# A recommendation tower on one Trainium2 core: smaller first tiles, ten pairs for nine, and another order of the first layers

### Which function is being tuned?

```python
e = stack([tbl_m[ids[:, m]] for m in range(32)], axis=1)      # 512 samples x 32 fields x 16, f32
xk = x0 = e
for W in (W0, W1, W2):                                        # W0: 32x32x64, W1 and W2: 32x64x64
    xk = relu(einsum('bmd,bhd,mhk->bkd', x0, xk, W))
    outs.append(sum(xk, axis=2))
h = concatenate([concatenate(outs, axis=1), dense_ctx], axis=1)   # 3*64 + 16
h = maximum(h @ W_top1 + b_top1, 0)                           # 512
h = maximum(h @ W_top2 + b_top2, 0)                           # 256
y = h @ W_top3
```

### What does the change do?

The tile sizes of the nine pairs (16, 24, six of 32, 24 samples) become ten (8, 16, 24, six of 32, 16). The layers up to the fourth pair stand in an order written by hand: layer 2 of the first two pairs comes early, that of the second in two parts, and layer 0 of the fourth pair stands between the third and the last unit of layer 1 of the third. To allow it, the fourth pair's h form goes into bank 0 of `left`. GpSimd takes no products in the first two pairs, and gathers for the third and fourth pair in groups of four, each behind a wait. SyncE stores and loads one half after the other in pairs 1 to 3. From the fourth pair on the order is as before.

```diff
...
-SAMPLES = [16, 24] + [32] * 6 + [24]
+SAMPLES = [8, 16, 24] + [32] * 6 + [16]
...
-GATHERS_FIRST = GATHERS_BEFORE[6]
...
+PARTS = [(0, 0, 0, 1), (1, 0, 0, 4), (0, 1, 0, 1), (2, 0, 0, 4), (1, 1, 0, 4), (0, 2, 0, 1), (2, 1, 0, 2),
+         (1, 2, 0, 3), (0, 3, 0, 1), (1, 2, 3, 4), (2, 1, 2, 4)]
+EVEN = 3
+GATHERS_FIRST = GATHERS_BEFORE[8]
...
-    few = {(1, 0): 0, (1, 1): 2, (2, 5): 4, (2, 6): 6, (2, 7): 6, (2, 8): 4}
+    few = {(1, 0): 0, (2, 0): 0, (1, 1): 0, (2, 1): 0, (1, 2): 2, (2, 6): 4, (2, 7): 6, (2, 8): 6, (2, 9): 4}
...
+VECTOR_AT = {}
+for _n, _p, _first, _end in PARTS:
+    for _k in range(_first, _end):
+        VECTOR_AT[_n, _p, _k] = len(VECTOR_AT)
+SELECTED = [(_n, _p) for _n, _p, _first, _end in PARTS if _n > 0 and _first == 0]
+FORM1 = [(_n, _p) for _n, _p, _first, _end in PARTS if _n > 0 and _first <= 2 < _end]
+COPIED = [(_n, _p) for _n, _p, _first, _end in PARTS if _n == 0 or _first <= 2 < _end]
...
+def h_bank(p):
+    return 0 if p == EVEN else 1
+BANKS = [[(_n, _p) for _n, _p, _first, _end in PARTS
+          if (h_bank(_p) == _bank if _n == 0 else _first == 0 if _bank == 0 else _first <= 2 < _end)]
+         for _bank in range(2)]
...
             for p in range(1, NP):
-                for t in range(2):
-                    store_x0(p, t)
-                for t in range(2):
-                    load_h(p, t)
-                for t in range(2):
-                    load_r0(p, t)
+                if p <= 3:
+                    for t in range(2):
+                        store_x0(p, t)
+                        load_h(p, t)
+                        load_r0(p, t)
+                else:
+                    for t in range(2):
+                        store_x0(p, t)
+                    for t in range(2):
+                        load_h(p, t)
+                    for t in range(2):
+                        load_r0(p, t)
                 for t in range(2):
...
-            pool.wait_ge(selected, 1)
-            for k in range(4):
-                gather(GATHERS_BEFORE[4] + 4 * k, GATHERS_BEFORE[4] + 4 * k + 4)
-                pool.wait_ge(z_vector_used, k + 2)
+            first = GATHERS_BEFORE[4]
+            pool.wait_ge(selected, selections(1, 0))
+            gather(first, first + 4)
+            pool.wait_ge(z_vector_used, VECTOR_AT[1, 0, 1] + 1)
+            gather(first + 4, first + 8)
+            pool.wait_ge(selected, selections(2, 0))
+            gather(first + 8, first + 12)
+            pool.wait_ge(z_vector_used, VECTOR_AT[0, 1, 0] + 1)
+            gather(first + 12, first + 16)
+            pool.wait_ge(selected, selections(1, 1))
+            gather(first + 16, first + 20)
+            pool.wait_ge(z_vector_used, VECTOR_AT[1, 1, 1] + 1)
+            gather(first + 20, first + 24)
+            pool.wait_ge(selected, selections(2, 1))
+            gather(first + 24, first + 28)
             first = GATHERS_FIRST
...
+            for n, p in FORM1:
                 if pool_units(n, p):
                     products(n, p)
                     gather(first, first + 8)
                     first += 8
+                if (n, p) == (1, EVEN - 1):
+                    pool.wait_ge(z_vector_used, VECTOR_AT[1, EVEN - 1, 2] + 1)
+                    gather(first, first + 8)
+                    first += 8
         @block.scalar
         def _(act):
-            def left_free(stage, t):
-                at = STAGE_AT[stage]
-                if at > 0:
-                    act.wait_ge(z_vector_ready, 2 * vector_after(STAGES[at - 1]) - 1 + t)
+            def left_free(bank, stage, t):
+                if bank_read(bank, stage):
+                    act.wait_ge(z_vector_ready, 2 * bank_read(bank, stage) - 1 + t)
             def copy_h(p):
                 for t in range(2):
                     act.wait_ge(h_loaded[t], 16 * (p + 1))
-                    left_free((0, p), t)
+                    left_free(h_bank(p), (0, p), t)
                     h_rows = h_form[:, t, 0:columns(p)]
-                    nc.scalar.activation(left[:, t, 1, 0:columns(p)], h_rows, ACT.Copy).then_inc(left_copied, 1)
+                    nc.scalar.activation(left[:, t, h_bank(p), 0:columns(p)], h_rows, ACT.Copy).then_inc(left_copied, 1)
                     if p > 0:
...
+            load_xj1(2, 0)
+            copy_xj1(2, 0)
+            relu(0, 1)
+            load_xj1(1, 1)
+            copy_xj1(1, 1)
+            relu(2, 0)
+            copy_h(2)
+            relu(1, 1)
+            load_xj1(2, 1)
+            relu(0, 2)
+            load_xj1(1, 2)
+            copy_xj1(1, 2)
+            copy_h(3)
+            copy_xj1(2, 1)
+            relu(0, 3)
+            load_xj1(1, 3)
+            relu(1, 2)
+            load_xj1(2, 2)
+            relu(2, 1)
+            for p in range(EVEN, NP - 1):
                 copy_xj1(1, p)
                 copy_h(p + 1)
                 relu(1, p)
-                if p == 2:
+                if p == EVEN:
                     load_top()
-                if p > 0:
-                    copy_xj1(2, p - 1)
+                copy_xj1(2, p - 1)
                 relu(0, p + 1)
                 load_xj1(1, p + 1)
-                if p > 0:
-                    relu(2, p - 1)
+                relu(2, p - 1)
                 load_xj1(2, p)
...
             products(0, 0, 0)
-            for p in range(NP):
-                for k in range(len(vector_units(1, p))):
-                    products(1, p, k)
-                    if k == 1:
-                        sum_d(0, p)
-                        if p == 1:
-                            sum_d(1, 0)
-                        if p == NP - 1:
-                            sum_d(2, p - 2)
+            all_products(1, 0, [(0, 0)])
+            products(0, 1, 0)
+            all_products(2, 0, [(1, 0)])
+            all_products(1, 1, [(0, 1), (2, 0)])
+            products(0, 2, 0)
+            products(2, 1, 0)
+            products(2, 1, 1)
+            products(1, 2, 0)
+            products(1, 2, 1)
+            sum_d(0, 2)
+            sum_d(1, 1)
+            products(1, 2, 2)
+            products(0, 3, 0)
+            products(1, 2, 3)
+            products(2, 1, 2)
+            products(2, 1, 3)
+            for p in range(EVEN, NP):
+                sums = [(0, p)]
+                if p == EVEN:
+                    sums.append((1, p - 1))
+                if p == NP - 1:
+                    sums.append((2, p - 2))
+                all_products(1, p, sums)
                 if p + 1 < NP:
                     products(0, p + 1, 0)
-                    if p > 1:
-                        sum_d(2, p - 2)
-                if p > 0:
-                    for k in range(len(vector_units(2, p - 1))):
-                        products(2, p - 1, k)
-                        if k == 1:
-                            sum_d(1, p)
+                    sum_d(2, p - 2)
+                all_products(2, p - 1, [(1, p)])
             for k in range(len(vector_units(2, NP - 1))):
                 products(2, NP - 1, k)
...
             vector_unit(0, 0, 0)
             squares(0)
             pe.wait_ge(select_loaded, 16)
             select(1, 0)
-            busy(4)
-            for p in range(NP - 1):
-                layer(1, p, {1: [lambda: select(2, p - 1)]} if p > 0 else {})
+            busy(2)
+            layer(1, 0)
+            select(2, 0)
+            busy(9)
+            vector_unit(0, 1, 0)
+            squares(1)
+            layer(2, 0, {1: [lambda: select(1, 1)]})
+            layer(1, 1)
+            select(2, 1)
+            busy(3)
+            vector_unit(0, 2, 0)
+            squares(2)
+            vector_unit(2, 1, 0)
+            select(1, 2)
+            vector_unit(2, 1, 1)
+            busy(3)
+            vector_unit(1, 2, 0)
+            vector_unit(1, 2, 1)
+            vector_unit(1, 2, 2)
+            pool_part(1, 2)
+            vector_unit(0, 3, 0)
+            squares(3)
+            vector_unit(1, 2, 3, True)
+            vector_unit(2, 1, 2)
+            select(1, 3)
+            vector_unit(2, 1, 3, True)
+            for p in range(EVEN, NP - 1):
+                layer(1, p, {1: [lambda: select(2, p - 1)]})
                 vector_unit(0, p + 1, 0)
                 squares(p + 1)
-                if p > 0:
-                    layer(2, p - 1, {1: [lambda: select(1, p + 1)]})
-                else:
-                    select(1, 1)
-                    busy(6)
+                layer(2, p - 1, {1: [lambda: select(1, p + 1)]})
             last = NP - 1
             layer(1, last, {1: [lambda: select(2, last - 1)]})
             early(0)
...
```

More of the change, by code:

```diff
@@ L38, with vector_count @@
 GATHERED = 4
[L41 to L49, removed]
-GATHERS_FIRST = GATHERS_BEFORE[6]
+def vector_count(n, p):
+    return 1 if n == 0 else 3 + (pool_chunks(n, p) < 4)
+PARTS = [(0, 0, 0, 1), (1, 0, 0, 4), (0, 1, 0, 1), (2, 0, 0, 4), (1, 1, 0, 4), (0, 2, 0, 1), (2, 1, 0, 2),
+         (1, 2, 0, 3), (0, 3, 0, 1), (1, 2, 3, 4), (2, 1, 2, 4)]
+EVEN = 3
```

(91 more changed lines are left out.)

### Where does the old version spend its time?

One profiled execution on the slowest core, in us unless ns is written; L12 is line 12 of the kernel. 1 busy time (PEld: TensorE's weight loads), 2 busy tenths in 40 slices (PEclk: granted clock), 3 DMA queues, 4 the chain that ended last, 5 costly groups with the idle time before them and its releaser, 6 DMA issues.

```text
span 362.3 us, 4006 instructions
## 1 busy us (share of the span) xinstructions
PE 317.1 (88%) x1522; PEld 118.5 (33%) x1522; DVE 274.2 (76%) x173; ACT 61.4 (17%) x122; POOL 253.8 (70%) x193
## 2 busy tenths in 40 slices
PE   0085765989699989999999999999999999998997
PEld 0042423435133423332333233323333333332435
DVE  0022743995999699999999999999999967945401
ACT  1000111120122012203300320131012205112012
POOL 5773672888988888797979788989756827927000
PEclk9997896999699999999999999999999999999999
DMA  5375826933885595349337914881492102100000
GB/s 173 46 243 115 336 21 150 394 92 72 267 315 124 118 389 170 65 136 395 88 66 251 348 21 72 293 301 12 94 347 83 32 14 62 43 2 0 0 2 0
DMA packets 52283, 52.08 MB, mean 144 GB/s; under 512 B 37574, under 2 KB 42568, under 8 KB 49064
## 3 DMA queue, kind: packets, MB, share of 16 engines
q1 hardware_dynamic: 41272, 39.92, 33.1%
q10 hardware_dynamic: 6896, 10.85, 11.0%
q0 software_dynamic: 4096, 1.06, 2.8%
HBM read 41.33 MB, written 2.10 MB: 120 GB/s over the span
## 4 chain that ended last, share of the span: by engine, by line
PE 61%; DVE 16%; issue 8%; another core or an unknown queue 6%; DMA 5%; ACT 2%; POOL 1%; SPq 1%; ACTq 0%; DVEq 0%
PE result L569 52%; DVE z_vector L519 15%; PE left L604 4%; DMA xj_forms<-x_sb 2%; PE result L619 1%; PE y_psum L619 1%; DMA h_form<-x_rows 1%; POOL gathered_rows L309 1%; PE result L625 1%; PE y_psum L625 1%; DMA gathered_rows<-table,row_index 1%; DMA table_base<-base 1%; PE left L693 1%; PE left L682 1%
## 5 line engine op out<-in xcount | busy, mean ns | idle before, releaser
L519 DVE TENSOR_TENSOR z_vector<-left,r_forms 128x2048 f32<-128x2048 f32 (+3 forms) x140 | 260.0, 1924 | 57.2 <-PE left L604 28.4
L569 PE MATMUL result<-z_vector,w_sb 128*64 128x512 f32 (+2 forms) x1056 | 212.9, 550 | 14.9 <-DVE z_vector L519 7.8
L324 POOL TENSOR_TENSOR z_pool<-r_forms,xj_forms 128x1024 f32<-128x1024 f32 (+2 forms) x60 | 131.7, 2230 | 34.6 <-DMA xj_forms<-x_sb 17.4
L309 POOL DMA_INDIRECT gathered_rows<-table,row_index x128 | 121.4, 949 | 43.3 <-issue 35.4
L569 PEld LDWEIGHTS result<-z_vector,w_sb 128*64 128x64 f32 x1056 | 76.7, 139 | 145.4 <-issue 123.5
L569 PE MATMUL result<-z_pool,w_sb 128*64 128x512 f32 (+2 forms) x240 | 51.8, 571 | 0.0
L384 ACT ACTIVATE x_sb<-result 128x512 f32<-128x512 f32 (+2 forms) x27 | 14.7, 550 | 176.4 <-PE result L569 146.3
L499 DVE TENSOR_REDUCE d_sums<-x_sb 128x32 f32<-128x512 f32 (+2 forms) x27 | 16.8, 625 | 19.9 <-ACT x_sb L384 19.9
L649 PE MATMUL y_psum<-w_sb 128*64 128x256 f32 x40 | 14.3, 533 | 17.5 <-DMA x_rows<-gathered_rows 17.5
L604 PE MATMUL left<-x_sb,select_sb 64*128 64x512 f32 (+2 forms) x72 | 19.9, 631 | 10.1 <-ACT x_sb L384 10.1
L569 PEld LDWEIGHTS result<-z_pool,w_sb 128*64 128x64 f32 x240 | 15.7, 136 | 34.1 <-issue 31.7
(11 more groups left out here) (36 smaller groups left out, 33.3 us busy)
## 6 DMA issues: line engine op xcount, KB each, us to landing
r_forms<-x_rows SPq DMA_DIRECT2D x24, 1024.0 KB
r_forms<-x_rows SPq DMA_DIRECT2D x8, 768.0 KB
xj_forms<-x_sb ACTq DMA_DIRECT2D x24, 256.0 KB
h_form<-x_rows SPq DMA_DIRECT2D x12, 256.0 KB
gathered_rows<-table,row_index POOLq DMA_INDIRECT x128
r_forms<-x_rows SPq DMA_DIRECT2D x4, 512.0 KB
x_rows<-gathered_rows SPq DMA_DIRECT2D x24, 64.0 KB, 2.5
xj_forms<-x_sb ACTq DMA_DIRECT2D x8, 192.0 KB
```

The costliest lines, as they stand in the source:

```text
L309: nc.gpsimd.indirect_dma_start(gathered_rows[:, half % GATHERED, g], None, table, bass.IndirectOffsetOnAxis(ap=row_index[:, at:at + 1], ax ...
L324: nc.gpsimd.tensor_tensor(z_pool[:, unit % NZP, t, :, 0:columns(p)], r_form(q, p, t)[:, s0:s1], xj1_forms[form_buffer(n, p)][:, t, 0:colum ...
L519: nc.vector.tensor_tensor(z_vector[:, unit % NV, t, 0:s1 - s0, 0:columns(p)], left[:, t, bank, 0:columns(p)].unsqueeze(1).broadcast_to([12 ...
L569: done = nc.tensor.matmul(result[n][K * t:K * t + K, 0:columns(p)], weights, z[:, t, 0:columns(p)], start=first, stop=last)
```

### How long did it take before?

| what | value |
|---|---|
| median of 3 (lowest, highest) | 364.58 us (362.2, 364.64) |
| profiled execution, own time / span | 364.09 us / 362.3 us |
| mean granted TensorE clock | 0.972 |
| TensorE busy | 317.1 us (88%) |
| VectorE busy | 274.2 us (76%) |
| GpSimd busy | 253.8 us (70%) |
| ScalarE busy | 61.4 us (17%) |
| chain that ended last | TensorE 61%, VectorE 16%, issue 8%, unknown 6%, DMA 5% |

### Faster or slower?

The kernel now needs 1.4% more time.

| | before | after |
|---|---|---|
| median (lowest, highest), 10 executions each | 364.51 us (360.8, 364.81) | 370.09 us (366.22, 376.11) |
| ratio, 95% interval | | 1.0139 (1.0094 to 1.0183) |
| profiled execution, own time / span | 364.09 / 362.3 us | 365.99 / 364.2 us |
| mean granted TensorE clock | 0.972 | 0.967 |
| TensorE, VectorE, GpSimd busy | 317.1, 274.2, 253.8 us | 322.8, 279.2, 246.9 us |

The change made the kernel about 1.4% slower, where a gain of 9 us had been forecast. The profiled execution of after is one of its quickest: the trace shows 1.9 us of a difference that is 5.6 us between the medians. The kernel after also spreads wider, 10 us against 4.

The account below looks back on a forecast made before the run. TensorE and VectorE nearly full from about 60 us, so the change acts on TensorE's earlier losses: gains of 10 and up to 4 us, costs of 2 and 3, net 9 from 364.6, about 355.5 us, between 347 and 363.

Parts of the forecast that it names:

- the early start: First pair: with four gathers feeding it, it starts some 5 us earlier and the first ReLU comes near 23 us.
- Work done at 60 us: Head of the kernel: 24 us of TensorE work done near 60 us instead of 14, a gain of 10.
- Layer 2 of waiting pairs and layer 0 of the fourth pair: Around 90 us: these layers fill part of TensorE's gap, giving up to 4 us back.
- New waits of small gather groups and of the fourth pair's forms: Cost of 3 us for new waits on small gather batches and the fourth pair's forms.
- The net gain of 9 us: Whole kernel: gains less costs, 9 us off 364.6, so about 355.5 us.
- One more pair's instructions: Whole kernel: the added pair's instructions and fixed costs take 2 us.
- The way to a slower kernel: ScalarE sits on layer 2 loads or late fourth-pair rows, TensorE idles, its clock drops: 370 us; slower at all 0.09.

### Why was the prediction wrong?

The forecast was 355.5 us, 9 us faster; the kernel after takes 370.09 us against 364.51 us, a ratio of 1.0139 (1.0094 to 1.0183).

**The main cause.** In the head, each layer of each small pair is a link of one chain: TensorE's last matmul, the ReLU, the selection, VectorE's products, TensorE again. The smaller first tiles make more and shorter links, and the waits between them ate the early start: with the new tile sizes in the old order the kernel took 368.42 us, 1.0117 of before (1.0054 to 1.0179), the same loss within the noise. A large part of these waits hangs on GpSimd's gathers. While gathers are under way, many of the updates by which TensorE tells of its ends come late and in a bunch, mostly 1.1 to 3.4 us behind the last gather of a stretch. With every gather of the third and later pairs replaced by GpSimd multiplications of the same 1.25 us, the nine-pair kernel takes 352.71 us, 0.9727 of before (0.9653 to 0.9802), and the ten-pair kernel 352.06 us, 0.9669 (0.9596 to 0.9741), and behind the first stretch of real gathers no update is over 0.41 us late. That the delay is tied to the gathers is thus shown; by what part of the chip it comes is not. These gathers cost 2.7% before and 4.7% after. The excess of 2.0%, some 7 us, is large enough for the whole loss of 1.4%, about 5 us; from the three intervals I estimate the excess at 3 to 11 us.

The other part of the miss remains without the late gathers: the two kernels then come out alike, 0.6 us apart by the medians where 9 had been forecast (by the two ratios 2 us, with some 4 us of uncertainty as an estimate). The ten-pair kernel then waits for an r form, for TensorE and for selections instead.

**How the trace tells it.** With gathers, VectorE starts at 100.11 us on a selection whose matmuls end at 95.26; with the fifth pair's 16 gathers replaced it starts at 92.51 on one that ends at 92.46. The Trainium skill, Perfetto Trace Analysis, section Tensor Engine Instruction, says that the profiler's end of a matmul is an estimate, and that the semaphore update is pushed only once PSUM has acknowledged the bytes. The trace agrees that the modelled end and the update can lie apart: by 9.6 us before, where the ReLU of the first pair's layer 1 waited from 47.62 to 57.24 us. Whether such a matmul ended later than modelled, or only its update came late, no run here shows. I had seen these "remote" waits and read them as waits for gathered rows and loads, which happened to end at the same times.

**Step by step.**

- The early start held: four first gathers for eight brought the first ReLU to 20.92 us, from 32.10; about 23 had been forecast.
- Work done at 60 us, forecast as 24 us against 14: this step failed in size. At 60.69 us the first pair and layer 1 of the second were done, about 20 us, but layer 0 of the third ended only at 68.36. Between, three ReLUs of 0.3 to 0.4 us were released 2.2 to 2.8 us behind their matmuls (at 34.55, 52.37 and 62.94 us).
- Layer 2 of waiting pairs and layer 0 of the fourth pair were to fill the gap near 90 us and give back up to 4 us. This failed outright: the gap moved to 93 to 100 us and grew, VectorE is idle for 7.12 us instead of 3.10, and 32 matmuls behind it took 9.79 us at a granted clock of 0.50, about the 10.04 us before. Of the 7.12 us, 4.85 lie behind the end of the selection that VectorE waited for.
- New waits of small gather groups and of the fourth pair's forms, forecast at 3 us: mis-sized even with no update held back. With stand-ins for the late gathers, VectorE still waits 9.8 us between 59 and 89 us in the ten-pair kernel (4.03 of it for an r form), against 1.3 us around the same layer in the nine-pair kernel. The net gain of 9 us failed with this step and the two before it: the first layer 1 with 32 samples starts at 100.11 us, 10.6 us later than in the nine-pair kernel, where the same start would have given a gain of 8.7 us.
- One more pair's instructions, 2 us: TensorE's busy time rose by 5.7 us, of which 2.6 are more warm-up matmuls; what is left, about 3, is near it.
- The way to a slower kernel that I had named gave 370 us, the number measured, by a ScalarE that sits on loads or on fourth-pair rows that come late, and by a clock that falls in more places. The clock's mean went only from 0.972 to 0.967, and behind the first pair VectorE waits on no r form in the kernel as it stands. So that number was met by luck, for a reason that had at most a small part.

**What isn't settled.** The size of the excess: the runs with stand-ins keep 20 real gathers in the nine-pair kernel and 12 in the ten-pair one, where the first ReLU still waits 3.3 us and 1.05 us on a late update, so a like replacement could leave less of it. The profiled executions don't show it either: each kernel's span is shorter by the same 11.8 us without the late gathers. The order by itself: an effect of it below about 0.8% can't be told from none. The wider spread of the kernel after (366.22 to 376.11 us, against 360.8 to 364.81) was not traced to one wait; with the late gathers replaced it takes 348.85 to 354.18 us. The stand-ins also take away the gathers' DMA packets and give the rows when GpSimd is done, where a gather's rows land some 1.3 us behind that (the gather issued from 7.75 to 8.69 us lands at 10.03), so a part of both gains can be that.

### What carries over to other kernels?

Where gathers run on GpSimd beside a chain of short dependent TensorE steps, count the links of the chain that fall into a stretch of gathers, and price each by the gap between the modelled end of the matmul and the start of what waited for it. Halving the tiles adds links, and each link that was held cost 2.2 to 4.9 us in the ten-pair kernel, where the matmuls of a whole layer with eight samples take 4 to 6 us. A "remote" release in a one-core program is a question, not a reason: line up the last matmul and the last gather before it is put down to a load. And a gain at the front counts only from the point where the engines stay full; follow it there before adding it to the end.

### What did the runs show of the hardware?

Updates of TensorE's semaphores were not late for all of a stretch of gathers. In the stretch of eight from 76.63 us of the kernel after, the updates at 77.66 and 81.13 us came within 0.2 us of their matmuls' ends, and that of 85.08 us came at 88.28. In groups of four gathers (4.7 us) some updates came at once (that of 30.29 us at 30.31) and the late ones by 2.2 to 4.2 us; in the stretch of twelve of the kernel before the late ones came by 1.9 to 9.6 us. Nor did every late one wait for the end of a stretch: those of 49.61 us (after) and 45.35 us (before) came at 52.35 and 47.24, with gathers still under way. It was TensorE's updates alone: those of VectorE, ScalarE and GpSimd that the two traces hold (some are missing) lie within 0.01 us of the ends of their instructions. With stand-ins, no update of TensorE behind the first stretch was over 0.41 us late, in four traces.
